# A graph attention layer: where the table columns for the score picks are addressed, register loads in fours, and block products without loops

## The edit

- Attention, picks: ScalarE loads the block registers of a coming chunk and copies the 24 columns of each tile to a fixed buffer `picked`, and TensorE's picks read that buffer at fixed addresses. A new semaphore `s_tg` tells TensorE that half a chunk is copied. The picks of chunk 1 move ahead of the first chunk's scores.
- Attention, tiles: TensorE loads a chunk's tile registers in groups of four tiles (seven places) and no longer in two groups of 13.
- Block products: all 26 blocks are written out without loops. Blocks are turned straight from `Hn`, two blocks ahead, without the stage; the self bias of layer 2 is added by VectorE while it takes the block, and no longer by a matmul; the outgoing table blocks have three stages in place of two; the attention products alternate between four PSUM banks.

```diff
+STAGES = 3
-        t2_stage = xg....[:, 0:2 * R * D].rearrange("p (s n) -> p s n", s=2)
+        t2_stage = xg....[:, 0:STAGES * R * D].rearrange("p (s n) -> p s n", s=STAGES)
+        picked = sb("picked", [P, K, 6 * H], BF)
...
 ScalarE
-            def turn_blocks(n, source, mark_v, mm_used):
-                ...
-                    for s in range(2):
-                        act.activation(stage[:, s, :], source[...], ACT.Copy).then_inc(s_st, 1)
-                    for s in range(2):
-                        act.wait_ge(s_tp, NB * n + 2 * i + s + 1)
-                        act.wait_ge(s_of, mm_used + 2 * i + s + 1)
-                        act.activation(lt[:, s, :], turned[s], ACT.Copy).then_inc(s_lt, 1)
-                    ...
+            def copy_turned(n, b, slots):
+                act.wait_ge(s_tp, NB * n + b + 1)
+                if b > 1:
+                    act.wait_ge(s_mo, NB * n + b - 1)
+                act.activation(lt[:, b % 2, :], slots[b % len(slots)], ACT.Copy).then_inc(s_lt, 1)
...
+            for b in range(NB):
+                if b + 2 < NB:
+                    copy_turned(1, b + 2, turned1)
+                act.wait_ge(s_mo, NB + b + 1)
+                if b >= STAGES:
+                    act.wait_ge(s_t2[b % STAGES], 16 * (b // STAGES))
+                act.activation(t2_stage[:, b % STAGES, 512:1024], ps[:, (3 * (b % 2) + 1) * BK:(3 * (b % 2) + 2) * BK],
+                               ACT.Copy).then_inc(s_ae, 1)
...
+            def copy_targets(t):
+                for q in range(2):
+                    blocks = nc.values_load_multi_w_load_instructions(
+                        b0_row[0:1, bass.ds(t, 1), 0, q * HK:(q + 1) * HK].rearrange("p o k -> p (o k)"),
+                        engines=(mybir.EngineType.Activation,), ...)[1]
+                    act.wait_ge(s_qmm, 2 * t + q + 1)
+                    for x, b in enumerate(blocks):
+                        last = act.activation(picked[:, q * HK + x, :], sdst3_rows[:, bass.ds(b * (3 * H), 6 * H)], ACT.Copy)
+                    last.then_inc(s_tg, 1)
             def weights(i, s, j, more=True):
...
                 if more:
                     act.wait_ge(s_xg[s], 16 * K * (j + 1))
                     next_indices(i + 2, s)
+                    copy_targets(i + 2)
                 act.wait_ge(s_dif, 2 * i + 2)
                 act.wait_ge(main.mm, mm(1) + K * i)
                 act.activation(e_two[:, s, :], dif, ACT.Exp).then_inc(s_exp, 1)
...
 VectorE
+            def take_relations(b):
...
+                dve.tensor_copy(t2_stage[:, s, 0:512], ps[:, bank:bank + BK]).then_inc(s_xb, 1)
+                dve.tensor_tensor(cen[:, b, :], ps[:, bank + 2 * BK:bank + 2 * BK + D], BS[:, :], ALU.add).then_inc(s_xb, 1)
...
-            target_chunk(0, 0)
+            target_picks(0, 0)
+            target_scores(0)
+            target_picks(1, 1)
...
-            target_chunk(1, 1)
+            target_scores(1)
...
 TensorE
+            def load_tiles(i, k):
+                return [nc.values_load_multi_w_load_instructions(
+                    b0_row[0:1, bass.ds(i, 1), w, k:k + min(4, K - k)].rearrange("p o k -> p (o k)"),
+                    engines=(PE,), ...)[1] for w in range(2)]
...
+            def pipeline(n, source, slots, product):
+                def turn(b):
+                    if b >= len(slots):
+                        pe.wait_ge(s_lt, NB * n + b - len(slots) + 1)
+                    if n > 0 and b in (0, PARTS[0].stop):
+                        pe.wait_ge(ready[source], 1 if b == 0 else 2)
+                    pe.transpose(slots[b % len(slots)], (Hn if n > 0 else agg)[:, b, :], ident[:, :]).then_inc(s_tp, 1)
+                turn(0)
+                turn(1)
+                for b in range(NB):
+                    if b + 2 < NB:
+                        turn(b + 2)
+                    pe.wait_ge(s_lt, NB * n + b + 1)
+                    product(b)
...
-                pe.matmul(ps[:, o + 2 * BK:o + 2 * BK + D], ones[0:1, :], BS[:, :], start=True, stop=False)
-                return pe.matmul(ps[:, o + 2 * BK:o + 2 * BK + D], lt[:, s, :], WS[:, :], start=False, stop=True)
+                pe.matmul(ps[:, bank + 2 * BK:bank + 2 * BK + D], rows, WS[:, :], start=True, stop=True).then_inc(s_mo, 1)
...
-                                     sdst3_rows[:, bass.ds(regs[x] * (3 * H), 6 * H)], start=True, stop=True)
+                                     tables[x], start=True, stop=True)
...
 in chunk():
-                regs = [load_blocks(i, 0, w) for w in range(2)]
-                picks = load_blocks(t, 0) if targets else None
+                regs = load_tiles(i, 0)
                 pe.wait_ge(s_rs, 2 * i + 2)
...
                         if targets and p in (2, 3):
-                            pick_half(t, p - 2, picks)
-                            picks = load_blocks(t, 1) if p == 2 else None
+                            q = p - 2
+                            pe.wait_ge(s_tg, 2 * i + q + 1)
+                            pick_half(t, q, [picked[:, q * HK + x, :] for x in range(HK)])
...
-                    if k == HK:
-                        regs = [load_blocks(i, 1, w) for w in range(2)]
-                    b, reaches = (r[k % HK] for r in regs)
+                    if k % 4 == 0 and k > 0:
+                        regs = load_tiles(i, k)
+                    b, reaches = (r[k % 4] for r in regs)
```

More of the change, by code:

```diff
@@ L162, in build @@
         sq = oh.rearrange("p k w -> p (k w)")[:, 0:NPAD].rearrange("p (b d) -> p b d", d=D)
-        t2_stage = xg.rearrange("p k d -> p (k d)")[:, 0:2 * R * D].rearrange("p (s n) -> p s n", s=2)
+        t2_stage = xg.rearrange("p k d -> p (k d)")[:, 0:STAGES * R * D].rearrange("p (s n) -> p s n", s=STAGES)
         at = 0
@@ L211, in build @@
         carry = sb("carry", [1, 2, H * K])
-        other = sb("other", [1, P])
         base_row = sb("base_row", [1, T // 2], I32)
+        other = base_row[:, 0:P].bitcast(FP)
+        picked = sb("picked", [P, K, 6 * H], BF)
         base_f = arena[0:1, 2 * T:2 * T + T // 2]
@@ L238, in build @@
         st = sb("st", [P, 6, NB])
-        stage = sb("stage", [P, 2, P])
         lt = sb("lt", [P, 2, P])
@@ L247, in build @@
         WS = sb("WS", [P, D])
-        BS = sb("BS", [1, D])
+        BS = sb("BS", [P, D])
         WLn = sb("WLn", [P, D])
@@ L275, in build @@
         gated = [arena[:, 2 * NPAD + s * 2 * D:2 * NPAD + (s + 1) * 2 * D] for s in range(2)]
-        turned = [ps[:, (6 + s) * BK:(6 + s) * BK + P] for s in range(2)]
+        turned1 = [ps[:, (6 + s) * BK:(6 + s) * BK + P] for s in range(2)]
         s_rows = sem("index_rows_loaded")
@@ L294, in build @@
         s_xw = sem("rows_weighted")
-        s_st = sem("block_staged")
         s_tp = sem("block_turned")
@@ L300, in build @@
         s_ae = sem("act_block_out")
-        s_t2 = [sem(f"tab2_block_written{k}") for k in range(2)]
+        s_t2 = [sem(f"tab2_block_written{k}") for k in range(STAGES)]
         s_row = [sem(f"lo_rows_loaded{k}") for k in range(2)]
@@ L304, in build @@
         s_qmm = sem("half_picked")
+        s_tg = sem("half_tables_copied")
         s_z = sem("chunk_scores_added")
@@ L397, in _ @@
                 (WR[:, :, :], wrel.rearrange("r k d -> k r d")),
-                (WSn[:, :], wself), (BS[:, :], bself.rearrange("(p d) -> p d", p=1)),
+                (WSn[:, :], wself), (BS[:, :], bself.rearrange("(p d) -> p d", p=1).broadcast_to([P, D])),
                 (WLn[:, :], wlin), (WE[:, :], wedge),
@@ L442, in _ @@
             t2 = tab2.rearrange("(b p r) d -> b p (r d)", p=P, r=R)
-            with sp.Fori(0, NB // 2) as i:
-                for s in range(2):
-                    sp.wait_ge(s_of, OF["rel"] + 2 * i + s + 3)
-                    sp.dma_start(t2[bass.ds(2 * i + s, 1), :, :].rearrange("o p n -> (o p) n"), t2_stage[:, s, :]).then_inc(s_t2[s], 16)
+            for b in range(NB):
+                sp.wait_ge(s_of, OF["rel"] + b + 3)
+                sp.dma_start(t2[b, :, :], t2_stage[:, b % STAGES, :]).then_inc(s_t2[b % STAGES], 16)
             sp.wait_ge(ready["dst_pads"], 1)
@@ L551, in _ @@
                     gather(slow, n + 1, n, tabs[n], idx)
-            for t in s_t2:
-                pool.wait_ge(t, 16 * (NB // 2))
+            for k, t in enumerate(s_t2):
+                pool.wait_ge(t, 16 * len(range(k, NB, STAGES)))
             def gather_relations(i, s):
@@ L605, in std @@
                     mark(name + "_std")
-            def turn_blocks(n, source, mark_v, mm_used):
-                act.wait_ge(ready[mark_v], 1)
-                def pair(i, first=False):
-                    for s in range(2):
-                        act.activation(stage[:, s, :], source[:, bass.ds(2 * i + s, 1), :].rearrange("p o d -> p (o d)"), ACT.Copy).then_inc(s_st, 1)
-                    for s in range(2):
-                        act.wait_ge(s_tp, NB * n + 2 * i + s + 1)
-                        act.wait_ge(s_of, mm_used + 2 * i + s + 1)
```

(116 more changed lines are left out.)

## The program it belongs to

```python
def layer2(x, W_rel, W_self_w, W_self_b, edge_index, edge_type):     # 8 relations
    out = x @ W_self_w.T + W_self_b
    h = jnp.einsum('nd,rdo->rno', x, W_rel)
    agg = jax.ops.segment_sum(h[edge_type, src], dst, num_segments=n)
    return jax.nn.relu(out + agg / deg)

def layer3(x, edge_index, edge_attr, ...):                            # 4 heads of 32
    xl = (x @ W_lin.T).reshape(N, H, C)
    x_j, x_i = xl[src], xl[dst]
    alpha = (x_i * att_src).sum(-1) + (x_j * att_dst).sum(-1) + (ef * att_edge).sum(-1)
    alpha = leaky_relu(alpha, 0.2)
    e = jnp.exp(alpha - segment_max(alpha, dst)[dst])
    alpha = e / (segment_sum(e, dst)[dst] + 1e-16)
    out = segment_sum(x_j * alpha[..., None], dst)
    ...
```

## Where the time went without the edit

| | |
|---|---|
| median of 3 runs | 3366.69 us (3365.05 to 3369.24) |
| the profiled execution: its time | 3361.53 us |
| the profiled execution: its span | 3359.7 us |
| busy TensorE / VectorE / GpSimd / ScalarE | 67% / 53% / 57% / 13% |
| mean granted clock of TensorE, share of full speed | 0.609 |

### One profiled run, no edit

The page is one execution under the profiler, slowest core; times in us unless marked ns, Lnnn a source line. Parts: engine busy times, 40 slices in busy tenths (PEclk is TensorE's granted clock), DMA queues, the critical chain, the costliest instruction groups (busy, mean ns, idle before and its releaser), DMA issues.

```text
span 3359.7 us, 52794 instructions
## 1 busy us (share of the span) xinstructions
PE 2244.0 (67%) x12987; PEld 1792.7 (53%) x12988; DVE 1780.6 (53%) x4809; ACT 446.3 (13%) x1075; POOL 1924.6 (57%) x2151
## 2 busy tenths in 40 slices
PE   1777776959676666666666764467677676776773
PEld 1111113949435666655555652467677676776773
DVE  7888887272425343443434434455555555555556
ACT  0544444333220000000000002000000000000001
POOL 2877770000017777777777771776666766677640
PEclk6555557979896666667666675555555555555555
DMA  3000000000043222222222222232222222222210
GB/s 52 0 0 0 0 0 0 0 1 0 38 148 61 57 60 57 60 58 60 60 57 60 58 55 61 74 81 66 67 65 67 77 67 67 64 67 77 56 32 20
DMA packets 184854, 163.97 MB, mean 49 GB/s; under 512 B 136895, under 2 KB 150957, under 8 KB 184813
## 3 DMA queue, kind: packets, MB, share of 16 engines
q0 software_dynamic: 51584, 107.40, 13.0%
q1 hardware_dynamic: 133229, 56.05, 6.7%
HBM read 145.93 MB, written 17.41 MB: 49 GB/s over the span
## 4 chain that ended last, share of the span: by engine, by line
PE 28%; issue 22%; POOL 21%; DVE 15%; PEld 6%; DVEq 4%; DMA 3%; ACT 1%; SPq 0%; PEldq 0%; POOLq 0%; ACTq 0%
POOL arena L562 20%; PE ps L1599 13%; PEld ps L1448 6%; PE ps L1600 4%; DVE arena L895 3%; DVE arena L747 2%; DMA arena<-tab,idx_two 2%; PE ps L1490 2%; DVE arena L903 1%; DVEq L887 1%; PE ps L1404 1%; PE ps L1554 1%; DVE arena L1147 1%; DVE arena L1238 1%; PE ps L1440 1%
## 5 line engine op out<-in xcount | busy, mean ns | idle before, releaser
L562 POOL DMA_INDIRECT arena<-tab,idx_two x806 | 774.1, 960 | 741.3 <-issue 735.2
L580 POOL DMA_INDIRECT arena<-tab,idx_two x806 | 811.7, 1007 | 419.8 <-issue 298.5
L1404 PE MATMUL ps<-arena 128*128 128x128 f32 x3224 | 681.7, 384 | 344.3 <-DMA arena<-tab,idx_two 240.7
L1599 PE MATMUL ps<-arena 128*128 128x128 f32 x1660 | 635.8, 487 | 331.1 <-issue 282.7
L1404 PEld LDWEIGHTS ps<-arena 128*128 128x128 f32 x3224 | 601.4, 282 | 424.8 <-issue 424.7
L1599 PEld LDWEIGHTS ps<-arena 128*128 128x128 f32 x1660 | 447.0, 329 | 344.1 <-issue 341.7
L881 DVE TENSOR_SCALAR arena<-wide,rel 128x256 f32<-128x256 f32 x806 | 252.4, 386 | 555.5 <-PE ps L1404 555.1
L1600 PEld LDWEIGHTS ps<-arena 128*128 128x128 f32 x1660 | 453.5, 333 | 0.0
L1510 PE MATMUL ps<-arena 128*128 128x350 bf16 x806 | 307.2, 485 | 139.8 <-DVE arena L895 96.4
L527 POOL TENSOR_SCALAR arena<-wide_b,arena 128x128 bf16<-128x128 bf16 x496 | 313.2, 645 | 91.7 <-PE ps L1510 78.6
L1600 PE MATMUL ps<-arena 128*128 128x4 f32 x1660 | 354.7, 284 | 0.0
(11 more groups left out here) (217 smaller groups left out, 1746.9 us busy)
## 6 DMA issues: line engine op xcount, KB each, us to landing
arena<-tab,idx_two POOLq DMA_INDIRECT x1612, 2.5
arena<-dst_lo_row SPq DMA_DIRECT2D x31, 832.0 KB, 4.4
tab<-arena SPq DMA_DIRECT2D x26, 512.0 KB, 2.6
arena<-in_edge_attr_dram SPq DMA_DIRECT2D x30, 208.0 KB, 3.9
tab<-arena SPq DMA_DIRECT2D x1, 1716.0 KB, 9.9
arena<-in_dst_dram SPq DMA_DIRECT2D x4, 338.0 KB
out_dram<-X SPq DMA_DIRECT2D x1, 896.0 KB
out_dram<-X SPq DMA_DIRECT2D x1, 640.0 KB
```

What stands on the lines that cost most here:

```text
L562: pool.indirect_dma_start(out=xg[:, k, :], out_offset=None, in_=tab2, in_offset=bass.IndirectOffsetOnAxis(ap=idx_two[:, s, k:k + 1], axis= ...
L580: pool.indirect_dma_start(out=xg3[s][:, k, :], out_offset=None, in_=tab3, in_offset=bass.IndirectOffsetOnAxis(ap=idx_two[:, s, k:k + 1], a ...
L1404: return pe.matmul(acc[:, bass.ds(b * P + w * P, P)], one, xg[:, k, :], start=False, stop=False, skip_group_check=True)
L1599: pe.matmul(acc[:, bass.ds(b * P + w * P, P)], one, xw3[:, k, :], start=False, stop=False, skip_group_check=True)
```

## Forecast, written ahead of the run

The prediction took GpSimd's gathers, 35.8 us a chunk, to bound the attention loop once TensorE's waits shrank. Savings of 90 (loop) + 21 (relation blocks) + 8 (attention blocks) = 119 us gave 3248 us, range 3210 to 3305.

## On the chip

The kernel now needs 3.7% less time.

The changed kernel takes 3244.94 us (median of 4 runs, 3238.9 to 3245.93) against 3367.97 us of the kernel before beside it (3365.05 to 3371.81): a ratio of 0.9628, 95% interval 0.9597 to 0.9658. The prediction was 3248 us. The profiled span fell from 3359.7 to 3237.1 us, by 122.6 us.

The account below looks back on a forecast made before the run.

Parts of the forecast that it names:

- TensorE's two long gaps go: Attention loop, TensorE's register loads: 3.5 us and about 4 of the 5.7 us removed, leaving TensorE about 31.4 us.
- the gain ends at GpSimd: Attention loop: GpSimd's gathers, 35.8 us a chunk, limit the gain to near 3 us a chunk.
- The term for the loop: Attention loop: near 3 us gained a chunk over the 29 chunks that pick, 90 us in all.
- GpSimd's floor of 35.8 us a chunk: Attention gathers: 811.7 us busy plus 298.5 us of issue, 1110.2/31 = 35.8 us a chunk.
- The term for the block products: Outside the loop: relation block pairs from 6.95 to 5.3 us, 21 us saved, plus some 8 from attention blocks.
- Layer 3's blocks up to the first gather: Attention blocks, outside the attention loop: some 8 us saved.
- The way to the other side: Attention loop: uncovered load waits and late ScalarE copies cost 2 us more a chunk, giving 3400 us; slower 0.06.

## Review

### Why the prediction was right

**The main cause.** The kernel became 123 us faster for two reasons that add up. The block products, written out as a pipeline, gave 50 us: with them alone the kernel took 3313.4 us where the one before took 3363.6 us on the same chip. The rest, some 70 us, came from the attention loop, where TensorE no longer stood still for register loads; the gain ended where GpSimd's gathers took over as the pacer. With 22 gathers a chunk in place of 26, and all other work kept, the chunk fell from 35.99 to 30.81 us; that shows the pacer. In both kernels a chunk lasts about as long as its gathers' mean times with the 0.30 us of issue ahead of each: 26 x (1.069 + 0.30) = 35.6 us and 22 x (1.095 + 0.30) = 30.7 us. The prediction of 3248 us was met within 3.1 us (3244.9), but its parts were not: the block products were put some 22 us too low and the loop some 22 us too high, and that these errors cancelled is luck.

**The step "TensorE's two long gaps go": held.** The gaps of 3.54 and 5.74 us are gone from its timeline, and in the loop the tile matmuls' idle time without a releaser fell from 274.2 to 0.3 us.

**The step "the gain ends at GpSimd": held, and more strictly than said.** The prediction took 7.5 us of gaps as removed and let 3 us a chunk of that count. In fact either half was enough. With ScalarE's picks but the old loads by 13 the kernel took 3232.9 us (0.9612 of the kernel before beside it), with a gap of 5.79 us in a chunk; with the loads in fours but TensorE's own picks it took 3234.1 us (0.9614), with one of 4.58 us; both are level with the whole change (0.9628, interval 0.9597 to 0.9658). TensorE only traded one wait for another: 5.91 us ahead of the turned scores with the whole change, 1.89 us there when the gap of 5.79 us was back.

**The term for the loop, 3 us a chunk and 90 us in all: too large.** Even by itself it was rounded up: 3 us over the 29 chunks that pick are 87. It measured 55.9 us from the first to the last gather and 12.4 us in the tail, 68 us together. Three sizes in it were wrong.
- The chunk that was read took 38.85 us. VectorE rescales sums once at each chunk's start, and the first and last starts of these 31 instructions, before and after, give the mean chunk:

```profile
L1255 DVE TENSOR_TENSOR ps<-ps,arena x31: 298/300/300, 2140.6 to 3279.7; 128x128 f32 x31
```

```profile
L1252 DVE TENSOR_TENSOR ps<-ps,arena x31: 298/300/300, 2078.7 to 3160.2; 128x128 f32 x31
```

  That is 1139.1/30 = 38.0 us before and 1081.5/30 = 36.0 us after: 1.9 us a chunk gained, and not 3.
- GpSimd's floor of 35.8 us a chunk was worked out from all idle time put down to issue, 298.5 us. One piece of that is the wait for the table ahead of the very first gather (the timelines of GpSimd, before and after):

```profile
2085.83 0.94 POOL L580 DMA_INDIRECT arena<-tab,idx_two  x1 [68.71 <-issue]
```

```profile
2031.53 0.94 POOL L579 DMA_INDIRECT arena<-tab,idx_two  x1 [55.22 <-issue]
```

  Without it the floor by the rows of before is (811.7 + 298.5 - 68.7)/31 = 33.6 us.
- The gathers did not keep their cost. They went from 811.7 to 861.5 us busy, 1.6 us a chunk, and the floor by the rows of after is (861.5 + 292.6 - 55.2)/31 = 35.5 us. So the loop ended at 36.0 us a chunk, next to the 35.8 us of the prediction, but only because these two errors nearly cancel.

**Why the gathers became slower.** Before, GpSimd waited 3.9 us a chunk for VectorE, and VectorE's work in that time met no gather. After, it hardly pauses; more gathers start beside a one-hot, and each of these is held longer. Counted over the 806 gathers of each trace, by the VectorE work in the first 350 ns of each (a one-hot of a tile or, in 16 and 12 cases, of the picks):

| VectorE work at the gather's start | before: gathers, mean ns | after: gathers, mean ns |
|---|---|---|
| none | 348, 943 | 297, 943 |
| a one-hot | 265, 1129 | 328, 1243 |
| other | 193, 954 | 181, 959 |

Of the gathers' 49.8 us more, the larger number is worth some 12 us (63 more, each 0.186 us over 943 ns) and the longer hold some 37 us (328 times 0.114 us); why each hold grew, the runs don't show. With the tiles' one-hots left out, the gathers' mean fell from 1069 to 974 ns and the kernel to 3168.6 us, so the slowdown is shown to come from them. They are not shown to be all of it: the time that gathers took beyond 950 ns each fell from 99 us in all to 24 us, and not to nothing. The picks' one-hots and each chunk's first stayed in that kernel.

**The term for the block products, 29 us: too small, 50 us measured.** For a pair of relation blocks the prediction expected 5.3 us in place of 6.95 and gave no sum for it; the relation matmuls alone were 1.98 + 1.88 us of that, so some 1.4 us were left for the rest. Start to start a pair takes 4.10 us, of which 2 x 1.88 are relation matmuls: nearly all of the rest is hidden, and layer 2 gave 38.8 us and not 21. That the block products give this by themselves, 50 us in all, the run with them alone shows.

Layer 3's blocks up to the first gather gave 12.6 us and not 8, and there the clock helped. Its products, before and after:

```profile
L1496 PE MATMUL ps<-WL,lt x52: 431/434/596, 2048.7 to 2073.3; 128*128 128x136 f32 x52
```

```profile
L1497 PE MATMUL ps<-WL,lt x52: 279/282/593, 2007.0 to 2020.0; 128*128 128x136 f32 x52
```

Before, TensorE was busy 91% of 2048.7 to 2074 us, with waits for ScalarE's copies in between, and the granted clock there was 0.50 (1.2 GHz). After, it was busy without a pause from 2007 to 2010 us, where the clock was still 0.55, and from 2010 to 2021 us the clock was 1.00 (2.4 GHz). At the lower level blocks came every 0.67 us (2007.78, 2008.45, 2009.11), so 26 of them would have taken 17 us in place of 13: an estimate of 4 us for the clock. In layer 2's products the clock hardly differed, 0.94 before and 0.96 after.

**The way to the other side did not come.** The forecast's counter-case was that fourteen small load groups cost about 1 us each and that ScalarE's copies come late. TensorE's rows show no such wait. A ScalarE copy took 207 ns, near the 224 ns that had been assumed, and in the chunk that was read the copies with their loads took 7.1 us (2314.46 to 2321.58), where some 13 had been assumed; after them ScalarE still waited 4.48 us for VectorE before its exponential.

### What to carry to other kernels

When a wait of the pacing engine is removed, work out the next engine's time for one period from rows within the loop: take out one-time waits, such as that for a table ahead of the first transfer, and average over all periods. The gain ends there, so two cures of the same engine need not add; measure each alone before keeping both. And don't take the next engine's cost as fixed: here a gather went from 1007 to 1069 ns once GpSimd hardly paused.

### What the runs showed of the hardware that was not expected

Gathers on GpSimd and one-hots on VectorE hold each other up, and which of the two waits depends on how far the gather has come. In rows L1144 is VectorE's one-hots and L579 the attention gathers. GpSimd's and VectorE's timelines, after:

```profile
2321.13 0.94 POOL L579 DMA_INDIRECT arena<-tab,idx_two  x1 [0.30 <-issue]
...
2323.63 1.64 POOL L579 DMA_INDIRECT arena<-tab,idx_two  x1 [0.30 <-issue]
```

```profile
2321.36 0.82 DVE L1144 TENSOR_SCALAR arena<-wide,rel 128x256 f32<-128x256 f32 x2
...
2323.53 0.59 DVE L1144 TENSOR_SCALAR arena<-wide,rel 128x256 f32<-128x256 f32 x2
```

The gather of 2323.63 began within two one-hots and took 1.64 us. That of 2321.13 began 0.23 us ahead of two one-hots and kept its 0.94 us, while these took 0.82 us in place of 0.59. That last gather is no rule, though. Over the loop after the change, 52 gathers had their first one-hot begin 0.2 to 0.3 us behind their own start; 47 of them took more than 1 us, and their mean was 1.51 us (before the change, 32 of 34). It is from 0.4 us on that the gather mostly goes free: none of the 77 whose first one-hot began 0.4 to 0.9 us behind them took more than 0.96 us (before the change, 12 of 135 took over 1 us). And there the one-hots pay: those that began 0.6 to 0.7 us into a gather took 404 ns on average, against 340 ns with no gather under way and 338 ns for those that began 0.2 to 0.3 us into one.

The one-hots may not be the only VectorE work that holds a gather. With the tiles' one-hots left out, 56 gathers had a product of rows and weights in their first 0.35 us and, up to 0.95 us, no other VectorE work than such two-input operations (TENSOR_TENSOR); 23 of these gathers took over 1 us.

The Trainium skill, in "SBUF — State Buffer", section "Who interferes with whom", says that VectorE and GpSimd share a pair of ports: a VectorE instruction in one of the modes that take it and GpSimd keep each other off it for a whole instruction, and whoever issues first goes first. The counts agree in that the one that waits changes with the order, at about 0.4 us behind a gather's recorded start; the ports themselves, and the mode of the one-hots, show in no trace here.
